# Layer 0 of a graph network: adding the logits to the one-hot mask on ScalarE for both edge groups

## What was changed

ScalarE makes the adds of both groups, eight instructions a step in place of four, and now waits itself until TensorE has read the slot of the step before. VectorE's four instructions of 128 columns, each an add of a scalar and a maximum, become one maximum of 512 columns. The order of the engines' other work is the same.

```diff
                         if c:
                             ac.wait_ge(minus_ready.h, minus_ready.done(*c))
                             ac.wait_ge(leak.h, leak.done(*c))
-                            for h in range(4):
-                                last = nc.scalar.activation(xm[:, 0, h, :], mb[:, c[1] % 2, 0, :], ACT.Identity,
-                                                            bias=a4[:, c[1] % 2, 0, h:h + 1])
+                            ac.wait_ge(xm_t.h, xm_t.free(*c, 1))
+                            for g in range(G):
+                                for h in range(4):
+                                    last = nc.scalar.activation(xm[:, g, h, :], mb[:, c[1] % 2, g, :], ACT.Identity,
+                                                                bias=a4[:, c[1] % 2, g, h:h + 1])
                             last.then_inc(xm0_ready.h, 1)
...
                         ve.wait_ge(xm0_ready.h, xm0_ready.done(i, u))
                         ve.wait_ge(leak.h, leak.done(i, u, 3))
                         ve.wait_ge(xm_t.h, xm_t.free(i, u, 1))
-                        for h in range(4):
-                            last = nc.vector.scalar_tensor_tensor(
-                                xm[:, 1, h, :], mb[:, u % 2, 1, :], a4[:, u % 2, 1, h:h + 1], xm[:, 0, h, :],
-                                ALU.add, ALU.max)
+                        last = nc.vector.tensor_tensor(xm[:, 1], xm[:, 0], xm[:, 1], ALU.max)
                         last.then_inc(xm_ready.h, 1)
```

## The program it belongs to

```python
# alpha0: logits of four heads for each edge, from the gathered source and destination rows
logit = (leaky(m1_s @ W_alpha).reshape(e, 4, 16) * alpha_dot).sum(-1)
ex    = exp(logit - max over the edges of dst[dst])
alpha = ex / (den[dst] + 1e-16)                 # den: sum of ex over the edges of dst
val_s, val_v = m1_s @ Ws_val, m1_v . Wv_val     # then gated, a second tensor product, and
h   = [m2_s @ Ws_vlin, m2_v . Wv_vlin]          # four heads of values
agg = segment_sum(alpha * h, dst)
```

## Where the time went without the edit

| what | before |
|---|---|
| median of 3 runs | 10586.93 us (10585.63 to 10588.15) |
| profiled execution | 10591.7 us, span 10590.0 us |
| PE busy | 8848.7 us, 84% |
| DVE (VectorE) busy | 8595.6 us, 81% |
| ACT (ScalarE) busy | 6941.2 us, 66% |
| POOL (GpSimd) busy | 6505.0 us, 61% |
| mean granted TensorE clock | 0.927 of full speed |

### Profiler output for the unedited kernel

One profiled execution on the slowest core, in us unless ns is written; L12 is line 12 of the kernel. 1 busy time (PEld: TensorE's weight loads), 2 busy tenths in 40 slices (PEclk: granted clock), 3 DMA queues, 4 the chain that ended last, 5 costly groups with the idle time before them and its releaser, 6 DMA issues. The chain is left out here.

```text
span 10590.0 us, 244509 instructions
## 1 busy us (share of the span) xinstructions
PE 8848.7 (84%) x46500; PEld 6213.8 (59%) x46501; DVE 8595.6 (81%) x31132; ACT 6941.2 (66%) x26255; POOL 6505.0 (61%) x9527
## 2 busy tenths in 40 slices
PE   3571049999999999999998988887899998988887
PEld 1250048888888888888886444445544446444445
DVE  7850049999999999999997999994577776999995
ACT  0020048888888888888885666663688886777774
POOL 0477777777777777777653555551466663555551
PEclk9965579999999999999998999996799998999996
DMA  7433322122222222222112444442233343444443
GB/s 300 41 81 76 70 48 36 36 36 36 36 36 36 36 37 36 36 36 36 26 20 69 93 92 92 92 92 42 52 68 67 67 65 71 93 92 93 92 92 57
DMA packets 1798442, 691.93 MB, mean 65 GB/s; under 512 B 1586190, under 2 KB 1677258, under 8 KB 1798346
## 3 DMA queue, kind: packets, MB, share of 16 engines
q0 software_dynamic: 219136, 411.56, 16.1%
q1 hardware_dynamic: 1572154, 275.26, 15.5%
q10 hardware_dynamic: 7056, 4.02, 0.1%
HBM read 514.24 MB, written 171.77 MB: 65 GB/s over the span
## 5 line engine op out<-in xcount | busy, mean ns | idle before, releaser
L914 POOL DMA_INDIRECT shared<-table,rec x2640 | 2544.9, 964 | 1695.8 <-issue 759.3
L997 PE MATMUL bank<-tp,oh 128*128 128x480 f32 (+1 forms) x2640 | 1280.7, 567 | 199.8 <-DVE tp L1073 185.8
L989 PE MATMUL bank<-w_fc,hT 128*128 128x448 f32 x2640 | 1217.6, 543 | 3.1 <-ACT hT L932 3.1
L948 ACT ACTIVATE tp<-tp,rec 128x64 f32<-128x64 f32 x3960 | 1017.4, 335 | 292.1 <-DVE tp L1044 279.2
L782 POOL DMA_INDIRECT rec_dst<-ACC x784 | 811.5, 1035 | 529.9 <-issue 497.8
L1612 POOL DMA_INDIRECT gat<-table,rec x880 | 890.0, 1011 | 220.6 <-issue 202.5
L1648 ACT ACTIVATE shared<-bank 128x512 f32<-128x512 f32 x1760 | 941.9, 585 | 123.5 <-PE bank L1723 120.7
L1599 POOL DMA_INDIRECT rec_src<-ACC x784 | 841.9, 1074 | 207.6 <-issue 185.7
L1723 PE MATMUL bank<-ident,tp 128*128 128x128 f32 x7040 | 934.5, 276 | 3.0 <-ACT tp L813 2.0
L983 PEld LDWEIGHTS bank<-efT,w_fc 128*128 128x128 f32 (+1 forms) x2640 | 457.9, 188 | 670.3 <-ACT efT L927 582.4
L1723 PEld LDWEIGHTS bank<-ident,tp 128*128 128x128 f32 x7040 | 831.8, 147 | 3.8 <-ACT tp L813 2.3
(11 more groups left out here) (266 smaller groups left out, 24207.2 us busy)
## 6 DMA issues: line engine op xcount, KB each, us to landing
shared<-table,rec POOLq DMA_INDIRECT x2640
rec_dst<-tp SPq DMA_DIRECT2D x44, 900.0 KB, 23.6
ACC<-in_attrs SPq DMA_DIRECT2D x56, 623.0 KB, 5.3
rec_src<-tp SPq DMA_DIRECT2D x44, 730.0 KB, 19.8
efr<-rec_src SPq DMA_DIRECT2D x440, 64.0 KB
efr<-rec_dst SPq DMA_DIRECT2D x440, 64.0 KB
ACC<-in_attrs SPq DMA_DIRECT2D x196, 130.0 KB
rec<-rec_dst SPq DMA_DIRECT2D x1320, 10.0 KB
```

The source lines that it names most:

```text
L914: nc.gpsimd.indirect_dma_start(out=gatx[:, u, g, 0:L.row], out_offset=None, in_=tables[L.n][:, :], in_offset=IOff(ap=rec[:, u, g, L.idx:L. ...
L948: done = nc.scalar.activation(t[:, g, lo:lo + 64], t[:, g, 0:64], ACT.Copy, scale=rec[:, u, g, L.y + k:L.y + k + 1])
L989: nc.tensor.matmul(pW[u % 2][:, 0:448], hT[:, u % 2, :], fc2[:, :], start=True, stop=True)\
L997: done = nc.tensor.matmul(pS[u][:, 0:TW], oh[:, u, g, :], products[u][:, g, 64:64 + TW], start=g == 0, stop=g == G - 1)
```

## Measured

The kernel now needs 3.5% more time.

| | median | range | ratio to before (95% interval) |
|---|---|---|---|
| before | 10590.28 us | 10585.63 to 10595.55, 8 runs | |
| after | 10959.16 us | 10954.91 to 10965.50, 8 runs | 1.0349 (1.0338 to 1.0360) |

The change makes the kernel slower by 369 us, 3.5%. That lies in the predicted range of 10,900 to 11,150 us, and 91 us under the predicted 11,050 us.

A forecast was written before the change was run, and what follows sets the result against it. The prediction took a loop of waits through TensorE, VectorE and ScalarE to set layer 0's edge step: 1.28 - 0.21 = 1.07 us more a step, about 470 us in 440 steps, giving 11,057 us; predicted 11,050, range 10,900 to 11,150.

The forecast's parts named there:

- A loss, from adds ahead of the copy: Layer 0's edge loop: four more ScalarE adds ahead of the copy lengthen the lap; 94% for slower by over 0.2%.
- 1.28 us for the four adds: ScalarE in layer 0's edge loop: the four added adds put 1.28 us into each step's lap.
- No engine is full, a loop of waits through all three sets the step: Layer 0's edge loop: TensorE 474.85, VectorE 472.06, ScalarE 421.29 us busy of 500; one lap of waits is 9.2 us.
- 0.21 us to be taken off: TensorE's turning of the logits: its 0.21 us wait for VectorE's maximum should vanish and comes off the added 1.28 us.
- That VectorE's shorter work makes TensorE's wait vanish: VectorE's single maximum saves 0.4 us beside the copy and value products; only TensorE's 0.21 us wait leaves the lap.

## Afterwards

### Why the direction and the range were right, and the size was too large

The change made the kernel slower, 10959.16 us after 10590.28 (ratio 1.0349, 1.0338 to 1.0360). The main cause: on ScalarE the four added adds stand ahead of the copy of the turned tensor product, and TensorE's value products wait for that copy. Four adds whose result nobody reads, put at that place in the kernel before, made it 10931.69 us (ratio 1.0324, 1.0306 to 1.0341). The same four adds behind the copy, in ScalarE's wait ahead of its tanh, left it at 10584.12 us (ratio 1.0001, 0.9991 to 1.0011). So it isn't the amount of ScalarE's work: ScalarE was busier with the adds behind the copy (475.38 us of 500) than in the changed kernel (444.13).

Nor is it, in the main, VectorE's wait for eight adds: in the slow one of these two kernels VectorE waited for four as before, and the ordinary steps, three of every four, took 9.92 us without a fall of the clock, just as in the changed kernel (9.20 before). That is about 235 us of the changed kernel's loss. The fourth step, the longest, is the exception: it stayed at 9.95 us there and takes 10.65 in the changed kernel, 77 us in all. The traces show this growth only where VectorE waits for eight adds, and no run sets it apart. In the kernel with the unused adds 102 falls of the clock stand in its place, so the nearness of the two totals is in part chance. The wait that the change added on ScalarE is in neither of these two kernels. The adds ahead of the copy also delay ScalarE's scaling of the second product, which stands behind it; but over the whole changed kernel TensorE waited 497 us for the copy and 4.3 us for the scaling.

Point by point:

- **A loss, from adds ahead of the copy: right.** With ScalarE's eight adds alone, VectorE keeping its four instructions, the kernel took 10943.86 us (ratio 1.0341, 1.0324 to 1.0359). In the changed kernel the value products start 2.96 us behind the start of the adds, in place of 1.81.
- **1.28 us for the four adds: a little too much.** One add alone takes 387 ns, but adds in a row overlap: four took 1.28 us and eight 2.43, so four more cost 1.15 us. The Trainium skill says of this in "ScalarE: Activation LUTs", section "What ACT_TABLE_LOAD costs", that an activation whose bias is one value for each partition takes about 280 ns and 0.833 ns a column, and that neighbours overlap by about 93 ns. Worked out from these figures, four more adds of 128 columns cost 4 x 294 ns = 1.17 us, an estimate; the trace agrees with 1.15.
- **"No engine is full, a loop of waits through all three sets the step": this step failed.** In an ordinary step of the kernel before, 9.20 us, VectorE went from one instruction to the next and waited for no other engine; its one gap was 0.19 us behind its own message. In a stretch of 500 us it waited 0.3 us for other engines. Its own queue set the step, and the loop through ScalarE's copy was shorter and had time to spare. At least 0.36 us of that is measured: with VectorE's half of the change alone (four adds on ScalarE, one maximum on VectorE) the ordinary steps that no fall of the clock touched took 8.84 us, about half of them, or 9.13, so the loop needs no more than 8.84. The loop with 1.15 us more takes 9.91 us, so without it about 8.76 (9.91 - 1.15), 0.44 us less than the 9.20 us that VectorE took. The 0.44 is worked out from the changed kernel itself and is no separate measurement; the measured 0.36 allows a growth of at most 1.15 - 0.36 = 0.79 us, and 0.71 came.
- **0.21 us to be taken off: too little.** It is that spare time, some 0.4 us, that has to be subtracted. I took only TensorE's short wait for VectorE's maximum. An ordinary step grew by 0.71 us where 1.07 was forecast. In four steps the kernel before takes three of 9.20 and one of 9.95 us; without falls of the clock the changed one takes three of about 9.92 and one of 10.65. That is 0.71 us on average, about 312 us in 440 steps.
- **That VectorE's shorter work makes TensorE's wait vanish: right that it vanishes, wrong in the cause.** TensorE's 0.21 us wait for the maximum also vanished where VectorE kept its four instructions of 1.14 us together. VectorE starts them ahead of the value products' end, since the copy now holds those up. The saving on VectorE is worth nothing in the changed kernel, because VectorE waits for TensorE and ScalarE there.
- **What the forecast lacked: the clock.** The granted clock, 1.00 before, was 0.98 in the stretch of 3000 to 3500 us after, with 75 falls to half speed in the loop where the kernel before has 5. The loop grew by 362 us, so about 50 us lie between it and the 312 us; the other 7 of the measured 369 us are outside the loop. Held against steps at the same place of a trip that no fall touched, the steps with a fall are 58 us longer in all in the changed kernel and 6 us in the one before: in the changed kernel an ordinary one took 11.16 us beside 9.92, the longest of a trip 11.09 beside 10.66. So about 50 us are the clock's. That share is read from the trace and not shown by a run: with four idle transposes ahead of the value products the falls moved to another pause, and the time stayed (ratio 1.0351, 1.0334 to 1.0368).

Two errors of the forecast pulled against each other: 1.07 in place of 0.71 us a step is 158 us too much in 440 steps, and the 50 us of the clock were missing. With the 7 us outside the loop they make the 101 us between the forecast loss of 470 us and the measured 369. Without the 50 us of the clock, which the forecast did not have, the time would have been about 10,909 us, only just inside the forecast range of 10,900 to 11,150 us. So it is in part luck that the result lies well inside.

### What to carry to other kernels

Before work is moved to the engine that has the most idle time, look for what stands behind it in that engine's queue, and who waits for it: here the same four adds a step cost 3.2% ahead of a copy and nothing behind it. To tell whether an engine's own queue or a loop of waits sets a step, read whether that engine waits for others within the step, and not only its share of busy time; if it doesn't, a longer loop is free up to the difference, and that difference has to be subtracted from what one adds. A gain on one engine can open a pause on TensorE, so look at the granted clock along with the time.

### What the runs showed of the hardware

With VectorE's half of the change alone (ScalarE keeps its four adds, VectorE takes one maximum of 512 columns), half of the undisturbed ordinary steps went from 9.20 to 8.84 us, and the kernel gained nothing (10589.29 us, ratio 1.0008, 0.9999 to 1.0018). The clock fell from 2.4 to 1.2 GHz 52 times in the loop, 232 us in all. Of these falls 50 came in the longest of a trip's four steps; in the one that was looked at closely TensorE had stood idle for 0.95 us ahead of the spreading of the maxima. Six useless transposes in that pause left 19 falls and 65 us, and the kernel took 10494.65 us (ratio 0.9911, 0.9895 to 0.9928). So work that does nothing can pay. Read from the lengths of the steps, about 66 of the 95 us gained in the loop are the clock's. Most of the rest is one VectorE instruction that took 0.98 us in place of 0.21 in 118 ordinary steps without the transposes and in 25 with them, for a reason that no run shows.

The Trainium skill tells in "TensorE: Matmul & The Clock Gate", section "A second HAM failure mode: psum-queue depth-cycling", of a kernel in which frequent short idle times between groups of matmuls made the clock go back and forth. These runs agree, with 5, 19, 52 and 75 falls in kernels that differ by a few instructions and whose longest pauses of TensorE in the loop are about 1 us (1.2 in the changed kernel, outside the first steps). With unused adds ahead of the copy in the kernel before it fell 102 times. The length of a pause alone doesn't tell whether the clock falls. The pause ahead of the spreading of the maxima was 0.65 us in the kernel before, and 5 of 119 had a fall soon behind them. It was 0.58 us in the changed kernel, with none behind 62, and 0.58 us in the changed kernel with four idle transposes ahead of the value products, with 89 behind 108. In the changed kernel all 75 falls came behind TensorE's wait for the copy instead. What decides between these places stays open. Where the idle time is filled matters: those four transposes left 90 falls in place of 75, at another pause.
